# Unread TensorE products in the waits of a four-layer graph network, tanh in place of sigmoid, PSUM banks shared by two node blocks, and row products issued in another order

## The chip, the core and the metric

The kernel runs on one core of a Trainium2 chip. The metric is device microseconds of one execution; the time shown is the median of three runs. The profile is that of one further execution, taken by the hardware profiler.

## What is computed

A node table `x` of 3125 rows and 256 columns goes through four graph layers, each of the form `x = x + layer(relu(layernorm(x)))`, over the same 50000 edges (`src`, `dst`). All of it is in 32-bit floats.

```python
h = relu(layernorm(x)); x = x + L0(h)      # GIN: segment sums, product, batch norm, product, batch norm
h = relu(layernorm(x)); x = x + L1(h)      # gated: see below
h = relu(layernorm(x)); x = x + L2(h)      # GIN again, 256 -> 256 -> 256
h = relu(layernorm(x)); x = x + L3(h)      # edge network, mean over the edges of a node

# L1, end of the layer
input_gate = sigmoid(i_i + h_i)
new_gate   = tanh(i_n + h_n)
return new_gate + input_gate * (h - new_gate)

# L2
h = x + segment_sum(x[edge_col], edge_row)
h = relu(batchnorm(h @ W1 + b1)); h = relu(batchnorm(h @ W2 + b2))

# L3
feat = concat([x_i, x_j - x_i]); msg = relu(feat @ W1 + b1) @ W2 + b2
out = segment_sum(msg, tgt) / (deg + 1e-8)
```

## The kernel before

The 3125 nodes are 25 blocks of 128 rows (the last has 53). A group is four blocks, so there are seven groups; a tile of the feature-major products is 512 nodes, so there are seven tiles too. Each engine has its own straight program and they meet at semaphores; nothing is scheduled by a planner, and what stands in a program stands in the order that the code writes. PSUM has eight banks, and the function `plan` gives every stage its banks in turn: `take_bank` makes TensorE wait until the bank's last content was read (`emptied`), and `done` tells the readers (`filled`).

The sums over edges are four passes (`PASSES`, with 196 groups of 256 edges): GpSimd issues indirect loads of table rows (L828, L854), VectorE makes one-hot matrices and adds, TensorE multiplies. Between the passes stand the stages that this document is about.

**The end of the gated layer.** ScalarE forms the gates tile by tile (L1146): tanh of the second half, sigmoid of the first. GpSimd subtracts (L904, `h - new_gate`, in two halves for each tile), VectorE multiplies by the input gate (L1811, `finish`), and TensorE adds up the new row table block by block in PSUM (L2294, stage `own2`, one bank for each block: `x`, the product, and for the first three tiles the second gate). For each group VectorE then takes row statistics (L1410, L1416), ScalarE the square root (L986), VectorE the reciprocal and the offset (L1423, L1424), and ScalarE writes the normed rows (L1154, `norm_own`) and copies the sum back (L1160, `copy_own`, which frees the banks). SyncE stores the normed rows to the table (L703, L707); the third pass (the one numbered 3) may gather only when the whole table has landed. `Tm` is the normed table in SBUF, `TT` its transpose (L2042, copied by ScalarE at L1014 and VectorE at L1451).

**The second GIN layer.** `up` and `down` are its two products (L2124). After each of them VectorE ends the batch statistics, ScalarE takes the root (L1070), and then scales tile by tile (L1076); TensorE has nothing to do until the first tile is scaled.

**The rows of the last layer.** For each group: `back2` (L2057) transposes the scaled tiles back to rows, in three PSUM banks for four blocks; VectorE adds them to `x` (L1444) and takes row statistics; ScalarE norms the rows (L994); TensorE transposes them (stage `T3`, L2042); then `rows_product` (L2321) forms `q3`, a 128 by 512 product for each block, copied by ScalarE (`take_q`, L1183) and stored as `qtable`. `full_rows` (L1842) is work of VectorE between. TensorE's loop over the groups is

```python
for g in range(len(TG) + 1):
    ...
    for t in normed_rows[:2]:
        rows_product("q3", t, 2)
    if g < len(TG):
        transpose_group(3, g)
    for t in normed_rows[2:]:
        rows_product("q3", t, 2)
    if g + 2 < len(TG):
        back_rows(g + 2)
```

where `normed_rows` are the blocks of group g - 1. Then come 25 products `p3` of the same line, and the loop over edges of the last layer (L2353, L1896, L1237, L2365).

Of the kernel before, what the change touches and what calls it, by code (L numbers as in the profile page):

```python
# [72 lines left out]
FULL_T = 3  # L73
STORE2 = 2
CLEAR0 = 3000
FOLD_AT = 8
# [53 lines left out]
def gnn_kernel(nc, a, out):  # L130
# [14 lines left out]
    with ctx:  # L145
# [3 lines left out]
        def sem(name):  # L149
            return ctx.enter_context(nc.semaphore(name))  # L150
# [171 lines left out]
        ring_rows = ring_w.rearrange("p (c s) -> p c s", s=HID)  # L322
        gst = Hm[:, g0 + 4 * D:g0 + 4 * D + GST * HID].rearrange("p (q f) -> p q f", f=HID)
        own_row = acc[:, spare:spare + HID]
# [135 lines left out]
        gates_less = sem("gates_less")  # L460
        gated = sem("gated")
        sig_ready = sem("sig_ready")
        own_ready = sem("own_ready")
# [53 lines left out]
        plan("in1", 2 * NT, (6, 7))  # L517
        plan("own2", NB)
        plan("T2", 2 * len(TG))
# [18 lines left out]
        def wait_emptied(eng, stage, k):  # L538
            b, c = jobs[stage][k]
            eng.wait_ge(emptied[b], c)  # L540

        def bank(stage, k):
# [213 lines left out]
        def _(pool):  # L756
# [154 lines left out]
            b, c = jobs["own2"][FULL_T * TB - 1]  # L911
            pool.wait_ge(filled[b], c)
# [45 lines left out]
        def _(act):  # L958
# [183 lines left out]
            for n in range(NT):  # L1142
                for f, func, ready in ((1, ACT.Tanh, gates_ready), (0, ACT.Sigmoid, sig_ready)):

                    at = gates_at[f][:, blocks_in(n), :]
                    nc.scalar.activation(at, at, func).then_inc(ready, 1)  # L1146

            def norm_own(g):
                n = NB // GROUP + g + 2
                deviations(n, 4 * g, len(blocks_of(g)))  # L1150
                act.wait_ge(ln_ready, n)
                for t in blocks_of(g):
                    r = rows(t)
                    nc.scalar.activation(Tm[0:r, t, :], wait_filled(act, "own2", t)[0:r, 0:D], ACT.Relu,  # L1154
                                         bias=lnb[0:r, t:t + 1], scale=lnr[0:r, t:t + 1]).then_inc(normed, 1)

            def copy_own(g):
                for t in blocks_of(g):
                    r = rows(t)
                    nc.scalar.copy(xt[0:r, t, :], ps[bank("own2", t)][0:r, 0:D]).then_inc(emptied[bank("own2", t)], 1)  # L1160
# [27 lines left out]
            for g in range(len(TG) + 2):  # L1188
                n = NB // GROUP + len(TG) + g + 2
                products = blocks_of(g - 2)  # L1190
                if 1 <= g <= len(TG):
                    take_transpose(3, g - 1)
                for t in products[:2]:
                    take_q(t)
                if g + 2 < NT:
                    scale_tile(U_at, 2, ACT.Relu, g + 2)
                if g < len(TG):
                    deviations(n, 4 * g, len(blocks_of(g)))
                    norm_blocks(n, 4 * g, len(blocks_of(g)))
                for t in products[2:]:  # L1200
                    take_q(t)
# [66 lines left out]
        def _(dve):  # L1268
# [127 lines left out]
            def ln_rows(blocks, back):  # L1396

                stats = []
                for t in range(blocks.start, blocks.stop + 2):
                    if back not in (None, "own2") and t < blocks.stop:  # L1400
                        add_back(back, t)
                    if t - 1 in blocks:
                        r = rows(t - 1)
                        if back == "own2":
                            at = wait_filled(dve, back, t - 1)[0:r, 0:D]
# [398 lines left out]
            def finish(n):  # L1804

                dve.wait_ge(gates_less, n + 1)
                dve.wait_ge(sig_ready, n + 1)
                b = blocks_in(n)
                for k in range(2):
                    t = agg[0][:, b, k * P:(k + 1) * P]  # L1810
                    last = V.tensor_tensor(t, t, gate_at(k, b), ALU.mult)  # L1811
                last.then_inc(gated, 1)

            finish(0)
            finish(1)
# [9 lines left out]
            sum_pass(3)  # L1825
            for t in range(NB - 8, NB):
                wait_emptied(dve, "own2", t)
            gin_input("z2", eps_col[2], "up2", 2)
# [127 lines left out]
        def _(pe):  # L1956
# [93 lines left out]
            def back(st, ready, count, blocks=range(NB)):  # L2050
                for t in blocks:
# [7 lines left out]
                    done(last, st, t)  # L2059

            def drained(stage):

# [221 lines left out]
            pass_end(2)  # L2284
            pe.wait_ge(gates_kept, 2 * UNITS + 1)
            for t in range(NB):
                r, n = rows(t), t // TB
                pe.wait_ge(gated, n + 1)
                if n >= FULL_T:
                    pe.wait_ge(own_ready, n - FULL_T + 1)  # L2290
                terms = [xt[0:r, t, :], agg[0][0:r, t, 0:D]] + ([gates_at[1][0:r, t, :]] if n < FULL_T else [])
                dst = take_bank("own2", t)
                for m, term in enumerate(terms):
                    last = mm(dst[0:r, 0:D], ident[0:r, 0:r], term, start=(m == 0), stop=(m == len(terms) - 1))  # L2294
                done(last, "own2", t)
            transposes(2)
# [18 lines left out]
            back_rows(1)  # L2315

# [10 lines left out]
            for g in range(len(TG) + 1):  # L2327
# [16 lines left out]

            def spread_pair(I, g, block0):
# [77 lines left out]
```

## Time and profile before

| | us |
|---|---|
| median of three runs | 3444.51 |
| lowest and highest of them | 3443.47, 3449.2 |
| the profiled execution's own time | 3442.76 |
| its span, first to last instruction | 3441.0 |

The profile's times are microseconds from the start of the span; the profiled execution's own time is 1.76 us longer than its span. A row of the trace names the engine, the line of the kernel, the operation and its tiles, with the count, the time and, in brackets, how long the engine had been idle and what released it. TensorE's 32-bit matmul shows as two instructions in the trace, its transpose as one. In a table by stretch each row has the stretch and its length, then busy time and (x) instructions of TensorE's matmuls, its weight loads, VectorE, ScalarE and GpSimd, then PEclk, the DMA share and GB/s. PEclk is the clock that TensorE was granted, 1.00 being 2.4 GHz and 0.50 being 1.2 GHz.

### The profile page before, as it was taken

How to read it: one execution, taken by the hardware profiler on the slowest of the kernel's cores; microseconds unless marked ns; L12 is line 12 of the kernel's file. 1: busy time of each engine (PE TensorE's matmuls, PEld its weight loads, DVE VectorE, ACT ScalarE, POOL GpSimd, SP SyncE). 2: the span in 40 equal slices, each digit the busy share in tenths (PEclk: the TensorE clock that was granted, in tenths of full speed). 3: DMA queues.
4: the chain of work that ended last, by engine and by line, in shares of the span. 5: the costliest groups of instructions: out<-in, count | busy, mean ns of one | idle time of the engine just before them, and what ended most of it. 6: DMA issues, size and time to landing. Idle time of an engine off the chain costs nothing.

```text
span 3441.0 us, 54968 instructions
## 1 busy us (share of the span) xinstructions
PE 2791.8 (81%) x11378; PEld 1787.4 (52%) x11379; DVE 2152.7 (63%) x6456; ACT 1133.7 (33%) x3024; POOL 2376.1 (69%) x2460
## 2 busy tenths in 40 slices
PE   4899966666785788778999887766668999999999
PEld 2444444444444455444333335444444479999998
DVE  7999944434346555656777655444444587888884
ACT  1899910000135000000000014000003467777772
POOL 4777777777777777777777766777771066666762
PEclk6999977777797799989999998677779999999999
DMA  4000033333205334446777773333331357777774
GB/s 151 2 2 2 2 102 104 105 104 104 78 13 166 106 116 126 126 123 191 207 207 209 208 201 100 104 104 104 104 104 32 116 161 212 215 212 214 214 212 142
DMA packets 184287, 438.90 MB, mean 128 GB/s; under 512 B 53892, under 2 KB 78591, under 8 KB 184201
## 3 DMA queue, kind: packets, MB, share of 16 engines
q0 software_dynamic: 135568, 372.32, 37.8%
q1 hardware_dynamic: 48633, 65.55, 5.8%
q8 instruction: 40, 0.66, 0.1%
q14 instruction: 46, 0.38, 0.0%
HBM read 403.39 MB, written 34.24 MB: 127 GB/s over the span
## 4 chain that ended last, share of the span: by engine, by line
PE 46%; issue 15%; POOL 10%; DMA 10%; DVE 4%; ACT 2%; DVEq 1%; ACTq 0%; POOLq 0%; SPq 0%
PE psum L2084 14%; PE psum L2365 11%; PE psum L2105 7%; POOL acc L828 6%; DMA acc<-table,stg_idx 6%; PE psum L2353 6%; DMA H<-gtable,stg_idx 3%; POOL recs L804 2%; PE psum L2321 2%; PE psum L2124 1%; PE psum L2393 1%; POOL H L854 1%; PE psum L2281 1%; DVE oh L1473 1%; DVE acc L1484 1%
## 5 line engine op out<-in xcount | busy, mean ns | idle before, releaser
L828 POOL DMA_INDIRECT acc<-table,stg_idx x1170 | 1120.1, 957 | 365.5 <-issue 325.2
L2084 PE MATMUL psum<-acc,oh 128*128 x2600 | 904.4, 498 | 448.0 <-DVE oh L1473 103.6
L2084 PEld LDWEIGHTS psum<-acc,oh 128*128 128x128 f32 x2600 | 598.6, 246 | 750.7 <-issue 657.8
L1027 ACT CAST stg_idx<-rec 128x2 int32 (+1 forms) x784 | 149.1, 193 | 1768.8 <-PE psum L2084 1307.2
L1484 DVE TENSOR_TENSOR acc<-acc,psum 128x257 f32 (+1 forms) x660 | 278.6, 422 | 643.2 <-PE psum L2084 627.9
L940 POOL DMA_INDIRECT TT<-qtable,stg_row x440 | 422.1, 959 | 199.9 <-issue 163.9
L1475 DVE TENSOR_SCALAR oh<-iota,stg_lw 128x128 f32<-128x128 f32 x1320 | 405.0, 364 | 92.9 <-issue 91.7
L854 POOL DMA_INDIRECT H<-gtable,stg_idx x391 | 374.9, 959 | 119.1 <-issue 96.0
L2105 PE MATMUL psum<-H,oh 128*128 x880 | 406.5, 603 | 43.0 <-SPq L641 29.5
L2365 PEld LDWEIGHTS psum<-oh,TT 128*128 128x128 f32 x3520 | 426.4, 192 | 19.4 <-issue 0.3
L2365 PE MATMUL psum<-oh,TT 128*128 128x128 f32 x3520 | 427.9, 275 | 0.0
L804 POOL DMA_INDIRECT recs<-acc,sst_idx x290 | 300.5, 1036 | 120.6 <-issue 85.4
L2173 PE MATMUL psum<-H 125*128 125x440 bf16 x1600 | 314.3, 350 | 14.5 <-ACT H L980 13.1
L1896 DVE TENSOR_TENSOR TT<-TT,psum 128x1024 f32<-128x1024 f32 x220 | 268.3, 1219 | 81.2 <-DMA TT<-qtable,stg_row 28.7
L2105 PEld LDWEIGHTS psum<-H,oh 128*128 128x128 f32 x880 | 158.5, 190 | 281.9 <-issue 281.2
L1237 ACT ACTIVATE TT<-TT 128x1024 f32<-128x1024 f32 x220 | 233.2, 1060 | 162.0 <-DVE TT L1896 156.7
L2353 PE MATMUL psum<-PT,ohT 128*128 x880 | 258.2, 415 | 12.5 <-issue 10.7
L2173 PEld LDWEIGHTS psum<-H 125*128 125x128 f16 (+1 forms) x1600 | 142.1, 98 | 187.0 <-issue 76.5
L1903 DVE TENSOR_TENSOR H<-H,psum 128x512 f32 x220 | 150.5, 684 | 34.5 <-PE psum L2365 34.0
L1492 DVE TENSOR_TENSOR H<-H,psum 128x256 f32 x220 | 92.1, 418 | 127.7 <-PE psum L2105 126.3
L2353 PEld LDWEIGHTS psum<-PT,ohT 128*128 128x128 f32 x880 | 150.4, 191 | 34.0 <-issue 15.8
L980 ACT ACTIVATE H<-H 125x128 f16<-125x128 bf16 x400 | 154.3, 386 | 0.0
(270 smaller groups left out, 3080.4 us busy)
## 6 DMA issues: line engine op xcount, KB each, us to landing
acc<-table,stg_idx POOLq DMA_INDIRECT x1173, 2.7
TT<-loc_dram SPq DMA_DIRECT2D x22, 320.0 KB, 4.9
TT<-qtable,stg_row POOLq DMA_INDIRECT x440, 4.7
Wm<-loc_dram SPq DMA_DIRECT2D x22, 320.0 KB, 5.0
H<-gtable,stg_idx POOLq DMA_INDIRECT x391, 3.7
gtable<-H SPq DMA_DIRECT2D x24, 256.0 KB, 2.1
qtable<-H SPq DMA_DIRECT2D x24, 256.0 KB, 2.1
table<-H SPq DMA_DIRECT2D x8, 640.0 KB
```

The costliest lines, as they stand in the source:

```text
L804: pool.indirect_dma_start(out=recs_dram[k], out_offset=bass.IndirectOffsetOnAxis(ap=index, axis=0), in_=rec, in_offset=None).then_inc(sc_d ...
L828: pool.indirect_dma_start(out=dst[:, c, 0:D], out_offset=None, in_=src, in_offset=bass.IndirectOffsetOnAxis(ap=stg_idx[:, c:c + 1], axis=0 ...
L854: pool.indirect_dma_start(out=ring_rows[0:r, c, :], out_offset=None, in_=gtable, in_offset=bass.IndirectOffsetOnAxis(ap=stg_idx[0:r, c:c + ...
L940: pool.indirect_dma_start(out=hbuf[:, c, :], out_offset=None, in_=qtable, in_offset=bass.IndirectOffsetOnAxis(ap=stg_row[:, q * CH_IT + c: ...
L1475: last = V.tensor_scalar(oh[:, c, :], iota1[:, :], stg_lw[:, c, 0:1], stg_lw[:, c, wcol:wcol + 1], ALU.is_equal, ALU.mult)
L1484: V.tensor_tensor(at, at, sum_bank(j)[:, 0:w], ALU.add).then_inc(added, 1)
L1896: V.tensor_tensor(t, t, spread_banks(g), ALU.add).then_inc(joined, 1)
L2084: last = mm(sum_bank(j)[:, 0:w], oh[:, 2 * j + k, :], rows_flat[:, ds(start[j] + k * S, w)], start=(k == 0), stop=(k == 1))
L2105: last = mm(sum_bank(j)[:, 0:w], oh[:, 2 * j + h, :], rows_in[:, ds(start[j] + h * step, w)], start=(h == 0), stop=(h == 1))
L2173: last = mm(ps[k][:, 0:CHUNKS], ring[:, c, :], hi_ring[:, c, :], start=False, stop=False)
L2353: last = mm(dst[:, k, :], ohT[:, 2 * j + k, :], PTf[:, ds(block0 * (2 * HID // P) + part * HID, HID)], start=(part == 0), stop=(part == 1))
L2365: last = mm(hidden_bank(g)[:, k * P:(k + 1) * P], hbuf[:, c, k * P:(k + 1) * P], oh[:, c, :], start=(c == 2 * j), stop=(c == 2 * j + 1))
```

## The change

Six edits, all between the second and the last pass:

- ScalarE's sigmoid becomes a tanh of half the argument; VectorE forms (tanh + 1) times the difference, and TensorE multiplies that by a matrix `half` of 0.5 on the diagonal instead of the identity. VectorE makes `half` once.
- VectorE subtracts for the first tile itself; GpSimd starts at the second, and reports each of its two halves.
- Two blocks share one bank of `own2`, so the eight banks hold sixteen blocks. ScalarE copies back within the loop for the first three groups (before: five) and leaves the other four groups to the end. TensorE's product that needs the gate comes last for each block.
- `keep_busy(n, ...)` issues n products of the identity with itself, 128 columns each, into a bank that nobody reads: 7 and 6 around the first gated block, 15 after `up2`, 15 after `down2`, 5 and 5 in the second group of `back2`, 4 behind the first `T3`, 14 ahead of the last loop.
- TensorE's loop over the groups issues `back_rows(g + 1)` behind the first two row products and ahead of `T3`, instead of `back_rows(g + 2)` at the end.
- ScalarE takes the first two row products ahead of the `TT` copy instead of behind it.

```diff
-        plan("own2", NB)
+        plan("own2", -(-NB // 2))
...
-            for n in range(NT):
+            for n in range(1, NT):
                 b = blocks_in(n)
                 pool.wait_ge(gates_ready, n + 1)
                 for k in range(2):
-                    last = nc.gpsimd.tensor_tensor(agg[0][:, b, k * P:(k + 1) * P], own_at(k, n), gate_at(2 + k, b),
-                                                   ALU.subtract)
-                last.then_inc(gates_less, 1)
+                    nc.gpsimd.tensor_tensor(agg[0][:, b, k * P:(k + 1) * P], own_at(k, n), gate_at(2 + k, b),
+                                            ALU.subtract).then_inc(gates_less, 1)
...
-                for f, func, ready in ((1, ACT.Tanh, gates_ready), (0, ACT.Sigmoid, sig_ready)):
+                for f, scale, ready in ((1, 1.0, gates_ready), (0, 0.5, sig_ready)):
...
-                    nc.scalar.activation(at, at, func).then_inc(ready, 1)
+                    nc.scalar.activation(at, at, ACT.Tanh, scale=scale).then_inc(ready, 1)
...
             for g in range(len(TG)):
                 norm_own(g)
-                if g < len(TG) - 2:
+                if g < OWN_MID:
                     copy_own(g)
-            copy_own(len(TG) - 2)
-            copy_own(len(TG) - 1)
+            for g in range(OWN_MID, len(TG)):
+                copy_own(g)
...
+                for t in products[:2]:
+                    take_q(t)
                 if 1 <= g <= len(TG):
                     take_transpose(3, g - 1)
-                for t in products[:2]:
-                    take_q(t)
...
+                if n == 0:
+                    dve.wait_ge(gates_ready, 1)
+                    for k in range(2):
+                        last = V.tensor_tensor(agg[0][:, b, k * P:(k + 1) * P], own_at(k, 0), gate_at(2 + k, b), ALU.subtract)
+                    link(last)
...
-                    last = V.tensor_tensor(t, t, gate_at(k, b), ALU.mult)
+                    last = V.scalar_tensor_tensor(t, gate_at(k, b), 1.0, t, ALU.add, ALU.mult)
...
+            def keep_busy(n, st, k):
+
+                wait_emptied(pe, st, k)
+                idle = ps[bank(st, k)]
+                for _ in range(n):
+                    mm(idle[:, 0:P], ident[:, :], ident[:, :], start=True, stop=True)
...
             up("up2", "z2", W1c, 2)
+            keep_busy(15, "z2", 2 * NT - 1)
             down("down2", W2c, 2, 8 * NT)
+            keep_busy(15, "down2", 7)
...
+                if 1 <= g < len(TG) - 1:
+                    back_rows(g + 1)
                 if g < len(TG):
                     transpose_group(3, g)
+                if g == 0:
+                    keep_busy(4, "down2", 8)
                 for t in normed_rows[2:]:
                     rows_product("q3", t, 2)
-                if g + 2 < len(TG):
-                    back_rows(g + 2)
...
             drained("out3")
+
+            keep_busy(14, "T3", 2 * len(TG) - 1)
```

ScalarE's program at the end of the row norms, from the fifth of the seven groups to the indices, where L986 is the root, L1154 the normed rows, L1160 the copy back and L1027 the indices for the next pass's gathers. Before:

```order
L986 ACTIVATE lnr<-lnmv,epst 128x4
L1154 ACTIVATE H<-psum,lnb,lnr 128x256 x4
L1160 COPY x<-psum 128x256 x4
L986 ACTIVATE lnr<-lnmv,epst 128x4
L1154 ACTIVATE H<-psum,lnb,lnr 128x256 x4
L986 ACTIVATE lnr<-lnmv,epst 128x1
L1154 ACTIVATE H<-psum,lnb,lnr 53x256
L1160 COPY x<-psum 128x256 x4
L1160 COPY x<-psum 53x256
L1027 CAST stg_idx<-rec 128x2 x7
```

Now, again from the fifth group (the root is L992, the normed rows L1161, the copy L1166, the indices L1033):

```order
L992 ACTIVATE lnr<-lnmv,epst 128x4
L1161 ACTIVATE H<-psum,lnb,lnr 128x256 x4
L992 ACTIVATE lnr<-lnmv,epst 128x4
L1161 ACTIVATE H<-psum,lnb,lnr 128x256 x4
L992 ACTIVATE lnr<-lnmv,epst 128x1
L1161 ACTIVATE H<-psum,lnb,lnr 53x256
L1166 COPY x<-psum 128x256 x12
L1166 COPY x<-psum 53x256
L1033 CAST stg_idx<-rec 128x2 x7
```

Eight copies, those of the fourth and the fifth group, moved from between the groups to behind the last normed rows; the indices for the gathers now stand behind thirteen copies instead of five.

TensorE's program from the second product of the GIN layer into the loop over the groups, before (L2124 the product, L2057 `back2`, L2042 `T3`, L2321 the row products; a row counts matmuls, of which each is two instructions in the trace):

```order
L2124 MATMUL psum<-H,Wm 128x512 x24
L2124 MATMUL psum<-H,Wm 128x53 x4
L2057 MATMUL psum<-ident,acc 128x128 x16
L2042 MATMUL psum<-ident,H 128x128 x8
L2057 MATMUL psum<-ident,acc 128x128 x8
L2321 MATMUL psum<-H,TT 128x512 x4
L2042 MATMUL psum<-ident,H 128x128 x8
L2321 MATMUL psum<-H,TT 128x512 x4
L2057 MATMUL psum<-ident,acc 128x128 x8
```

And now (L2147 the product, L2073 `back2`, L2058 `T3`, L2360 the row products, L2082 the unread products):

```order
L2082 MATMUL psum<-ident 128x128 x15
L2147 MATMUL psum<-H,Wm 128x512 x24
L2147 MATMUL psum<-H,Wm 128x53 x4
L2082 MATMUL psum<-ident 128x128 x15
L2073 MATMUL psum<-ident,acc 128x128 x14
L2082 MATMUL psum<-ident 128x128 x5
L2073 MATMUL psum<-ident,acc 128x128 x2
L2082 MATMUL psum<-ident 128x128 x5
L2058 MATMUL psum<-ident,H 128x128 x8
L2082 MATMUL psum<-ident 128x128 x4
L2360 MATMUL psum<-H,TT 128x512 x4
L2073 MATMUL psum<-ident,acc 128x128 x8
```

The third group's `back2` moved from ahead of the first row products to behind them, and unread products stand in the four places where TensorE's program had only a wait.

## Rows read from the trace of the kernel before

**Rows 1.** The page: span and instructions.
```profile
span 3441.0 us, 54968 instructions
```

**Rows 2.** Busy time in two stages: gates and row norms; the third gather pass.
```profile
2061.40:2107.70 46.30, 34.15 (x145) 28.59 (x146) 29.76 (x80) 37.22 (x82) 29.38 (x20) 0.86 0.29 94
2107.70:2601.50 493.80, 327.27 (x903) 214.58 (x901) 221.01 (x708) 38.97 (x194) 374.98 (x391) 0.74 0.36 104
```

**Rows 3.** Timeline of the gates: start, time, engine, line, operation, idle time.
```profile
2061.43 1.06 ACT L1146 ACTIVATE acc<-acc 128x1024 f32<-128x1024 f32 x1 [13.83 <-DVE acc L1494]
2062.50 1.28 ACT L1146 ACT_TABLE_LOAD   x1
...
2065.88 13.11 POOL L904 TENSOR_TENSOR acc<-TT,acc 128x512 f32<-128x512 f32 x10 [1.17 <-ACT acc L1146]
...
2068.30 6.06 DVE L1811 TENSOR_TENSOR acc<-acc,H 128x512 f32<-128x512 f32 x4 [2.03 <-POOL acc L904]
```

**Rows 4.** Timeline of the row norms, to the first gather of the next pass.
```profile
2076.25 0.30 ACT L986 ACTIVATE lnr<-lnmv,epst 128x4 f32<-128x4 f32 x1
...
2089.47 1.20 ACT L1160 COPY x<-psum 128x256 f32<-128x256 f32 x4
...
2089.99 0.67 PE L2294 MATMUL psum<-x,ident 128*128 128x256 f32 x2 [1.32 <-ACT x L1160]
...
2090.54 0.32 ACT L986 ACTIVATE lnr<-lnmv,epst 128x4 f32<-128x4 f32 x1
...
2094.41 0.30 ACT L986 ACTIVATE lnr<-lnmv,epst 128x4 f32<-128x4 f32 x1
...
2101.33 0.56 ACT L1154 ACTIVATE H<-psum,lnb,lnr 53x256 f32<-53x256 f32 x1 [0.42 <-DVE lnb L1424]
...
2107.74 0.98 POOL L828 DMA_INDIRECT acc<-table,stg_idx  x1 [6.26 <-DMA table<-H]
```

**Rows 5.** TensorE's granted clock after the two batch norms' waits.
```profile
2633.00:2637.10 4.10, 0.00 (x1) 0.00 (x0) 3.19 (x10) 2.16 (x6) 0.00 (x0) 1.00 0.00 0
2637.10:2640.50 3.40, 3.34 (x4) 1.51 (x5) 0.00 (x0) 3.40 (x6) 0.00 (x0) 0.50 0.00 0
...
2664.40:2667.80 3.40, 3.07 (x13) 2.10 (x13) 2.40 (x8) 3.04 (x5) 0.00 (x0) 0.50 0.03 8
2667.80:2671.20 3.40, 0.82 (x4) 0.37 (x4) 3.00 (x14) 2.15 (x5) 0.00 (x0) 0.99 0.00 0
```

**Rows 6.** Timeline of TensorE's loop over the groups.
```profile
2664.67 3.54 PE L2057 MATMUL psum<-ident,acc 128*128 128x128 f32 x14 [4.16 <-ACT acc L1076]
...
2673.50 0.69 DVE L1451 COPY TT<-psum 128x512 f32<-128x512 f32 x1 [1.20 <-PE psum L2042]
...
2677.34 0.41 PE L2057 MATMUL psum<-ident,acc 128*128 128x128 f32 x2 [2.60 <-DVE x L1444]
...
2677.59 5.34 PE L2321 MATMUL psum<-H,TT 128*128 128x512 f32 x8
...
2692.75 1.04 PE L2042 MATMUL psum<-ident,H 128*128 128x128 f32 x8
...
2693.62 3.60 PE L2321 MATMUL psum<-H,TT 128*128 128x512 f32 x8
...
2698.96 1.04 ACT L1183 COPY H<-psum 128x512 f32<-128x512 f32 x2
...
2699.05 0.41 PE L2057 MATMUL psum<-ident,acc 128*128 128x128 f32 x2 [1.18 <-DVE x L1444]
...
2702.74 1.04 PE L2042 MATMUL psum<-ident,H 128*128 128x128 f32 x8
...
2719.91 1.04 PE L2042 MATMUL psum<-ident,H 128*128 128x128 f32 x8
```

**Rows 7.** Timeline of the last loop's first products and of one later turn.
```profile
2780.33 4.73 PE L2353 MATMUL psum<-PT,ohT 128*128 x12 [3.52 <-issue]
...
2793.17 1.95 PE L2365 MATMUL psum<-oh,TT 128*128 128x128 f32 x16
```

More of the change, by code:

```diff
@@ L74 @@
 STORE2 = 2
+OWN_MID = 3
 CLEAR0 = 3000
@@ L323, in gnn_kernel @@
         gst = Hm[:, g0 + 4 * D:g0 + 4 * D + GST * HID].rearrange("p (q f) -> p q f", f=HID)
+        half = oh[:, CH_IT - 1, :]
         own_row = acc[:, spare:spare + HID]
@@ L461, in gnn_kernel @@
         gated = sem("gated")
+        half_made = sem("half_made")
         sig_ready = sem("sig_ready")
@@ L540, in wait_emptied, with own_sum @@
             eng.wait_ge(emptied[b], c)
+        def own_sum(t):
+            return ps[bank("own2", t // 2)][0:rows(t), t % 2 * D:t % 2 * D + D]
         def bank(stage, k):
@@ L1158, in copy_own @@
                 for t in blocks_of(g):
-                    r = rows(t)
-                    nc.scalar.copy(xt[0:r, t, :], ps[bank("own2", t)][0:r, 0:D]).then_inc(emptied[bank("own2", t)], 1)
+                    last = nc.scalar.copy(xt[0:rows(t), t, :], own_sum(t))
+                    if t % 2 or t == NB - 1:
+                        last.then_inc(emptied[bank("own2", t // 2)], 1)
             for g in range(len(TG)):
                 norm_own(g)
-                if g < len(TG) - 2:
+                if g < OWN_MID:
                     copy_own(g)
-            copy_own(len(TG) - 2)
-            copy_own(len(TG) - 1)
+            for g in range(OWN_MID, len(TG)):
+                copy_own(g)
             stage_first(3)
@@ L1404, in ln_rows @@
                         if back == "own2":
-                            at = wait_filled(dve, back, t - 1)[0:r, 0:D]
+                            wait_filled(dve, back, (t - 1) // 2)
+                            at = own_sum(t - 1)
                         else:
@@ L1804, in finish @@
             def finish(n):
-                dve.wait_ge(gates_less, n + 1)
+                b = blocks_in(n)
+                if n == 0:
[3 more added lines that the diff above has]
+                    link(last)
                 dve.wait_ge(sig_ready, n + 1)
-                b = blocks_in(n)
                 for k in range(2):
+                    if n:
+                        dve.wait_ge(gates_less, 2 * n - 1 + k)
                     t = agg[0][:, b, k * P:(k + 1) * P]
-                    last = V.tensor_tensor(t, t, gate_at(k, b), ALU.mult)
+                    last = V.scalar_tensor_tensor(t, gate_at(k, b), 1.0, t, ALU.add, ALU.mult)
                 last.then_inc(gated, 1)
+            V.tensor_scalar(half, ident[:, :], 0.5, None, ALU.mult).then_inc(half_made, 1)
             finish(0)
@@ L1825, in _ @@
             sum_pass(3)
-            for t in range(NB - 8, NB):
-                wait_emptied(dve, "own2", t)
+            for p in range(NB // 2 - 7, NB // 2 + 1):
+                wait_emptied(dve, "own2", p)
             gin_input("z2", eps_col[2], "up2", 2)
@@ L2285, in _ @@
             pe.wait_ge(gates_kept, 2 * UNITS + 1)
+            keep_busy(7, "in1", 2 * NT - 1)
+            pe.wait_ge(half_made, 1)
             for t in range(NB):
                 r, n = rows(t), t // TB
-                pe.wait_ge(gated, n + 1)
                 if n >= FULL_T:
                     pe.wait_ge(own_ready, n - FULL_T + 1)
[L2291 to L2295, printed above, removed]
+                else:
+                    pe.wait_ge(gates_ready, n + 1)
+                terms = [(ident, xt[0:r, t, :])] + ([(ident, gates_at[1][0:r, t, :])] if n < FULL_T else [])
+                terms.append((half, agg[0][0:r, t, 0:D]))
+                if t % 2 == 0:
+                    take_bank("own2", t // 2)
+                for m, (by, term) in enumerate(terms):
+                    if m == len(terms) - 1:
+                        if t == 0:
+                            keep_busy(6, "in1", 2 * NT - 1)
+                        pe.wait_ge(gated, n + 1)
+                    last = mm(own_sum(t), by[0:r, 0:r], term, start=(m == 0), stop=(m == len(terms) - 1))
+                if t % 2 or t == NB - 1:
+                    done(last, "own2", t // 2)
             transposes(2)
@@ L2314, in _ @@
             back_rows(0)
-            back_rows(1)
+            second = blocks_of(1)
+            back("back2", act_ready, lambda n: 10 * NT + 2 * (n + 1), second[:3])
+            keep_busy(5, "down2", 7)
+            back("back2", act_ready, lambda n: 10 * NT + 2 * (n + 1), second[3:])
+            keep_busy(5, "down2", 7)
             def rows_product(st, t, w):
```

5 lines of the change are left out of this document (3 added, 2 removed).

## The prediction

> **What bounds the kernel now.** I read the page for the span [rows 1], then a table of busy time by stage [rows 2], then the timeline of each stage that the change touches [rows 3, 4, 6, 7] and the granted clock by stretches where TensorE had waited [rows 5]. The reader is to see three things.
>
> First, the stage from the last gate sum to the first gather of the third pass lasts 46.3 us [rows 2] and no engine fills it. It is a chain: ScalarE forms gates, VectorE multiplies, TensorE sums, and seven rounds of statistics, root, normed rows follow. Its end is the landing of the table: the last normed row is written at 2101.89 and GpSimd's first gather starts at 2107.74, released by the table's DMA [rows 4]. From then on GpSimd is the clock: 391 gathers in 493.8 us are 1.263 us each, with nothing else between [rows 2]. So what the chain gives, the pass passes on whole.
>
> Second, in the GIN layer TensorE stands idle for each batch norm: 4.10 us after the first product, 4.16 after the second [rows 5, 6]. In the stretch behind the first wait the granted clock is 0.50 and TensorE gets four instructions done in 3.40 us [rows 5], against eight in 3.60 later [rows 6].
>
> Third, in the loop over groups TensorE does most of the work, but waits once in each turn for VectorE's addition, which frees a `back2` bank: 2.60 us in the first turn, 1.18 later [rows 6]. A turn is 9.99 us, from 2692.75 to 2702.74; the last two take 17.2 together [rows 6].
>
> **The change part by part.** *Gates and row norms.* The load of a second function table between the first tanh and the first sigmoid, 1.28 us [rows 3], goes, and with it the whole row of gates moves up 1.3. For ScalarE to be what counts, VectorE must be ready by then. Before, it was last: four multiplies under GpSimd's subtractions took 6.06 us and ended at 2074.36 [rows 3]. GpSimd began its second tile at 2065.88, behind its first and behind ScalarE's late third gate; now it begins at about 2064.4 (gates come every 0.95), and each half is handed on as it ends. That brings the multiplies' end to about 2072, and ScalarE's root, at 2076.25 before [rows 4], to 2074.9. In the next rounds VectorE still works against GpSimd and I leave 0.8 of the 1.3 at the fourth root (2090.54 before). From there ScalarE is the bound: 3.87 us from the fourth to the fifth root [rows 4], of which the copies are 1.20, 1.05 net of overlap. These go from the fourth and the fifth round, 2.1 together, and the wait of 1.32 of TensorE for a bank [rows 4] goes with the shared banks. Sum 2.9; I take 2.8. Bounds: 1.3, if VectorE's rounds keep their length, and 3.5. The thirteen copies are behind the last normed row now, 3.9 us at 1.20 for four; they lie beside the 5.85 us from that row to the first gather [rows 4], so they cost nothing while the landing stays above 4. The 13 unread products lie in the wait for the first gate product. VectorE's own subtraction of the first tile, and its `half`, fall into its wait for the gates.
>
> The Trainium skill (ScalarE: Activation LUTs, What ACT_TABLE_LOAD costs) puts a switch of tables at about 2.66 us, load and drain together; the trace shows 1.28 and the next gate 0.02 behind it, and by the page's figure the sum below would be 1.4 larger.
>
> *What an unread product costs.* The trace has none; the nearest row is that of 128 by 128 matmuls of the last loop, 16 instructions in 1.95 us [rows 7], so two instructions are 0.244. Then 15 are 3.7 us, below both waits of 4.1; 5 are 1.2, 4 are 1.0, 14 are 3.4. From below it could be 0.22 (1.04 for eight transposes, tail included [rows 6]), from above 0.43, two instructions at half clock.
>
> *First batch norm.* If the products hold the clock, the next four instructions take 1.7 instead of 3.4 [rows 5]: 1.7 us, straight on the path, since TensorE's products set the end of the stage. Bounds 0 and 1.7.
>
> *Second batch norm and groups.* Before, the first row products started at 2677.59, behind the third group's `back2`, whose last block had waited until 2677.34 [rows 6]. Now they stand directly behind the first `T3` and its copies. The later copy ended at 2674.19 [rows 6]; at the full clock the transposes ahead of it are some 0.9 shorter, so they start at about 2673.2, 4.4 earlier. They then take 3.4 instead of 5.2 (3.60 against 5.34 with the tail [rows 6]): 1.7 more. Behind them `back2`, 1.2 us of instructions, comes ahead of the second `T3`. So the second `T3` is 5.0 earlier. In a full turn TensorE's own work is 0.9 for `T3`, 6.9 for four row products, 0.9 for `back2`: 8.7. The wait for VectorE's addition now falls behind row products, as the statistics it belongs to start only when `back2` does; the next thing late is the bank of the third row product, which ScalarE frees behind its normed rows, at 0.5 for each copy [rows 6]. I follow one turn and get a wait of 0.4: 9.1 instead of 10.0. That holds for two turns, 1.8; the last two are at 8.6 each already [rows 6] and I give them nothing. Sum 6.8. Bounds: 3.2, if the first turn stays at half clock and the later ones keep their 10 us, and 7.7, if TensorE never waits. The `p3` products behind only move.
>
> *Ahead of the last loop.* TensorE waits 3.52 us there, and then runs twelve instructions in 4.73 [rows 7]. The 14 unread products start when the last bank was read, up to 0.9 later, and so may outlast the wait by as much; at the full clock the first four products of the loop, which VectorE waits for, are 0.8 shorter. I take a gain of 0.3, between -0.1 and 0.8.
>
> **The sum.** 2.8 + 1.7 + 6.8 + 0.3 = 11.6 us. Against the profiled execution's 3442.76 (a span of 3441.0 and 1.76 around it) that is 3431.2; the median of the runs shown is 1.75 above it, so 3432.9 there. I forecast 3432.
>
> **The rivals.** *The transposes don't hold the clock.* In the second group only 14 unread products stand among transposes. If the clock falls there as before, `T3` and the first row products keep their half clock: 0.9 + 1.7 less, a gain of 9.0, 3435. Against it: in the stretch from 2664.40, right behind an idle one, TensorE ran transposes alone, 13 of them, at a granted 0.50, and the next stretch was granted 0.99 [rows 5]. The Trainium skill (TensorE: Matmul & The Clock Gate, Part 4: PE-mode transpose) says that transposes don't count as activity in the same way, by which this rival would be the forecast; these rows speak against it for 32-bit transposes. 0.12.
>
> *The wait only moves.* The turn stays near 10 us, because ScalarE's copies free the row products' banks as late as VectorE freed those of `back2`. For it: both hang on the same round of statistics and normed rows. Against it: of the 10 us, 1.5 must then again be idle, and I find 0.4. Gain 9.8 at most, 8 if the first turn suffers too: 3434 to 3436. 0.12.
>
> *The gathers don't start sooner*, because the indices stand behind thirteen copies and the landing becomes shorter than they are. It decides below 4 us of landing, and the trace has 5.85 [rows 4]. Gain 8.8, 3435. 0.05.
>
> *Slower: the unread products outlast the waits.* If each took 0.43, 15 would last 6.5 and overrun both waits by 2.3, 14 by 2.5, the 5 and the 4 by 1.2: 8.3 us, and the 4.6 us from the clock wouldn't come. 11.6 - 8.3 - 4.6 = -1.3: 3444 to 3446. With 53 of these products on the path the gain is gone from 0.41 on, and 0.2% are lost at 0.53. For it: the first ones may run at half clock. Against it: TensorE is at 1.00 when both waits begin [rows 5]. 0.06.
>
> *No change*: something unseen behind, such as the stores of row products, holds the end where it was. For it speaks no row; the third pass and `p3` follow their starts. 0.05.
>
> **How the numbers follow.** The forecast has 0.60: 3432. A change of 0.2%, 6.9 us, is about what a measurement of this kernel can tell from none. Adding the lower bounds gives 4.4 us, 3440 on the median's scale; adding the upper 13.7, 3429 on the profile's; a little beyond for the spread of the runs gives 3428 to 3440, which holds the forecast and three rivals. Faster than 3437.6: the forecast and the first three rivals, 0.89, less what of them falls short; 0.87. Within 0.2%: 0.08. Slower: 0.05.
>
> **What would show it.** In the changed profile: one table load less, and the root of the first group some 13.5 us behind the last gate sum instead of 14.9; the first gather 2.8 earlier against the last sum; the clock at 1.00 through the second product; the first row products directly behind the first `T3`; turns near 9.1 us, with TensorE's wait no longer put down to VectorE's addition. I am wrong if the first gather isn't earlier, if the clock is 0.50 behind a batch norm in spite of the products, or if a batch norm's wait has grown beyond 4.2 us.

## Result and the profile after

The changed kernel takes 3431.77 us (median of six runs, 3430.34 to 3432.31), the kernel before 3446.74 us in the six runs beside and ahead of them (3443.47 to 3449.20). The ratio is 0.9957, 95% interval 0.9944 to 0.997. The forecast was 3432, from a median of 3444.51.

The profiled executions differ by less than the medians, and not only in the stages of the change. The span went from 3441.0 [rows 1] to 3430.6, 10.4 us. But the first gate came at 2063.36, 1.9 later than before [rows 3], through code that is the same in both. Most of that stands in the first GIN layer: its second product took 46.19 us in this execution and 44.79 before, at a granted clock of 0.86 and 0.93 in its first half, and the first gather of the second pass is 1.39 later (1065.88 and 1064.49). From the first gate to the last product of the last loop 12.44 us are won. So stage lengths, not totals, are compared below. They are differences of start times in the timelines:

| stage | before | after | change | forecast |
|---|---|---|---|---|
| first gate to first gather of the third pass | 46.31 | 43.12 | -3.19 | -2.8 |
| first gather to the end of `up2` | 525.26 | 525.05 | -0.21 | 0 |
| `down2` | 23.36 | 21.70 | -1.66 | -1.7 |
| first `back2` to second `T3` | 18.11 | 13.14 | -4.97 | -5.0 |
| second to last `T3` (five turns) | 44.97 | 42.72 | -2.25 | -1.8 |
| last `T3` to first product of the last loop | 52.58 | 53.29 | +0.71 | up to +0.9 |
| first to last L2353 (now L2396) | 603.47 | 602.61 | -0.86 | -0.8 |

The page of the changed kernel:

```profile
span 3430.6 us, 55240 instructions
```

Its timeline of the gates and row norms (columns as in [rows 3, 4]):

```profile
2063.36 1.06 ACT L1152 ACTIVATE acc<-acc 128x1024 f32<-128x1024 f32 x1 [13.74 <-DVE acc L1503]
2064.32 1.04 ACT L1152 ACTIVATE H<-H 128x1024 f32<-128x1024 f32 x1
...
2066.39 13.38 POOL L911 TENSOR_TENSOR acc<-TT,acc 128x512 f32<-128x512 f32 x10 [9.55 <-ACT acc L1152]
...
2068.13 5.99 DVE L1826 SCALAR_TENSOR_TENSOR acc<-H,acc 128x512 f32<-128x512 f32 x4 [1.05 <-POOL acc L911]
...
2075.47 1.28 ACT L992 ACT_TABLE_LOAD   x1
2076.76 0.30 ACT L992 ACTIVATE lnr<-lnmv,epst 128x4 f32<-128x4 f32 x1
...
2091.34 0.32 ACT L992 ACTIVATE lnr<-lnmv,epst 128x4 f32<-128x4 f32 x1
...
2094.20 0.30 ACT L992 ACTIVATE lnr<-lnmv,epst 128x4 f32<-128x4 f32 x1 [0.16 <-DVE lnmv L1425]
...
2100.03 0.56 ACT L1161 ACTIVATE H<-psum,lnb,lnr 53x256 f32<-53x256 f32 x1 [0.43 <-DVE lnb L1433]
2100.50 3.57 ACT L1166 COPY x<-psum 128x256 f32<-128x256 f32 x13
2103.91 0.80 ACT L1033 CAST stg_idx<-rec 128x2 int32<-128x2 f32 x7
...
2106.48 0.98 POOL L835 DMA_INDIRECT acc<-table,stg_idx  x1 [8.93 <-DMA table<-H]
```

Set against [rows 3, 4], each time less that of its first gate: the second gate follows without a load; the four multiplies take as long as before but end at 10.8 instead of 12.9; the first root stands at 13.40 instead of 14.82; from the fourth to the fifth root it takes 2.86 instead of 3.87. The last normed row is there at 2100.59 and the gather follows 5.89 later, released by the table; the copies and indices are done 1.8 us ahead of it.

TensorE's granted clock in the waits and behind them (columns as in [rows 5]), and its timeline:

```profile
2631.40:2635.50 4.10, 3.54 (x32) 3.35 (x30) 3.25 (x10) 2.16 (x6) 0.00 (x0) 1.00 0.00 0
2635.50:2639.00 3.50, 3.32 (x8) 1.63 (x9) 0.00 (x0) 3.50 (x6) 0.00 (x0) 1.00 0.00 0
...
2664.80:2668.20 3.40, 2.71 (x24) 2.39 (x23) 3.00 (x14) 2.37 (x5) 0.00 (x0) 1.00 0.00 0
2668.20:2671.60 3.40, 3.40 (x20) 2.46 (x20) 1.96 (x9) 2.46 (x5) 0.00 (x0) 1.00 0.03 5
```

```profile
2631.36 3.58 PE L2082 MATMUL psum<-ident 128*128 128x128 f32 x30
2635.68 21.70 PE L2147 MATMUL psum<-H,Wm 128*128 128x512 f32 x56 [0.74 <-ACT H L1082]
...
2661.53 0.87 PE L2073 MATMUL psum<-ident,acc 128*128 128x128 f32 x6 [0.74 <-ACT acc L1082]
...
2668.03 1.06 PE L2058 MATMUL psum<-ident,H 128*128 128x128 f32 x8 [0.20 <-issue]
2668.93 1.06 PE L2082 MATMUL psum<-ident 128*128 128x128 f32 x8
2669.93 3.67 PE L2360 MATMUL psum<-H,TT 128*128 128x512 f32 x8
...
2674.67 1.04 PE L2058 MATMUL psum<-ident,H 128*128 128x128 f32 x8
...
2683.40 0.41 PE L2073 MATMUL psum<-ident,acc 128*128 128x128 f32 x2 [0.17 <-DVE x L1453]
2683.64 1.04 PE L2058 MATMUL psum<-ident,H 128*128 128x128 f32 x8
...
2767.57 3.36 PE L2082 MATMUL psum<-ident 128*128 128x128 f32 x28 [1.11 <-DVE rec L1901]
2770.68 2.09 PE L2396 MATMUL psum<-PT,ohT 128*128 x8
```

The clock is 1.00 where it was 0.50 [rows 5]: eight instructions of `down2` stand in a stretch of 3.50 us, where four stood in 3.40. The 15 unread products fill the first wait but for 0.74. The first row products stand 8.40 behind the first `back2` instead of 12.92 [rows 6]. A turn is 8.97 instead of 9.99, and of the wait of 1.18 for VectorE's addition 0.17 is left.

### The profile page after: what moved, and what is told of

Its sections match the earlier page's. It is cut to its first block, busy times and chain, and to the rows that moved or that the text cites. A ratio compares the mean times of both kernels' runs of the same rounds, so it can differ in the third digit from the quotient of the medians.

```text
span 3430.6 us, 55240 instructions
## 1 busy us (share of the span) xinstructions
PE 2802.1 (82%) x11520; PEld 1798.9 (52%) x11521; DVE 2152.3 (63%) x6459; ACT 1133.3 (33%) x3023; POOL 2376.3 (69%) x2458
## 4 chain that ended last, share of the span: by engine, by line
PE 47%; issue 14%; DMA 9%; POOL 8%; DVE 4%; ACT 2%; DVEq 1%; ACTq 0%; POOLq 0%; SPq 0%
PE psum L2107 13%; PE psum L2408 11%; PE psum L2128 7%; POOL acc L835 7%; PE psum L2396 6%; DMA acc<-table,stg_idx 5%; PE psum L2147 4%; DMA H<-gtable,stg_idx 3%; PE psum L2360 1%; PE psum L2436 1%; PE psum L2304 1%; POOL H L861 1%; DVE oh L1482 1%; DVE acc L1493 1%; DVEq L554 1%
## 5 line engine op out<-in xcount | busy, mean ns | idle before, releaser
L1033 ACT CAST stg_idx<-rec 128x2 int32 (+1 forms) x784 | 149.2, 193 | 1770.5 <-PE psum L2107 1312.5
L2396 PE MATMUL psum<-PT,ohT 128*128 x880 | 256.8, 413 | 9.5 <-issue 8.0
L2396 PEld LDWEIGHTS psum<-PT,ohT 128*128 128x128 f32 x880 | 149.4, 190 | 29.7 <-issue 11.8
L986 ACT ACTIVATE H<-H 125x128 f16<-125x128 bf16 x400 | 154.3, 386 | 0.0
```

Source lines behind the costliest of these rows:

```text
L2396: last = mm(dst[:, k, :], ohT[:, 2 * j + k, :], PTf[:, ds(block0 * (2 * HID // P) + part * HID, HID)], start=(part == 0), stop=(part == 1))
```

## The experiments

In each kernel of the study the counts that ScalarE and TensorE load and wait on are bounded from below, which they aren't in the changed kernel; the first and the ninth kernel are controls with that alone. Kernels 2 to 8 are set against the first control, the last three against the second. The kernel before took 3445.34 us (median) beside the first four, 3450.49 (one run) beside the next four and 3447.73 beside the last four. Totals in brackets are single runs; the stages are those of the table above, and a turn is that from the second to the third `T3`. Ahead of each result stands what was expected of the run; its "theory" and its "rivals" are meant below.

| kernel | total, us (runs) | gate to gather | `down2` | `back2` to second `T3` | a turn |
|---|---|---|---|---|---|
| control, asserted | 3439.26 (11) | 43.14 | 21.70 | 13.14 | 8.98 |
| no unread products | 3446.61 (11) | 43.13 | 23.83 | 16.20 | 8.98 |
| old order | 3444.36 (11) | 43.06 | 21.70 | 15.55 | 9.98 |
| old gates | 3441.40 (11) | 46.33 | 21.70 | 13.14 | 8.98 |
| none in the groups | [3442.50] | 43.10 | 21.70 | 16.62 | 8.98 |
| sigmoid | [3438.93] | 44.21 | 21.70 | 13.14 | 8.98 |
| copies for five groups | [3443.11] | 45.05 | 21.70 | 13.13 | 8.98 |
| 30 in each wait | [3443.23] | 43.10 | 21.59 | 13.09 | 8.99 |
| control, 16 bits | 3434.51 (5) | 43.11 | 21.70 | 13.14 | 8.98 |
| none at the gates | [3432.41] | 43.13 | 21.70 | 13.14 | 8.98 |
| GpSimd first | [3437.29] | 43.61 | 21.70 | 13.13 | 8.98 |
| more of them | 3434.94 (5) | 43.14 | 21.70 | 13.13 | 8.98 |

The four stages of this table, where an edit doesn't touch them, repeat to within 0.1 us, while single totals differ by several: so a single profile settles such a stage, and several runs are needed for a total. A gather pass doesn't repeat like that: from the first gather to the end of `up2` it took from 524.88 (sigmoid) to 527.16 us (GpSimd first).

**Control with asserted bounds.**

```diff
-                skip_runtime_bounds_check_because="counted from the sorted edges")[1]
+                skip_runtime_bounds_check_because=None if held else "counted from the sorted edges")[1]
```

> The changed kernel with nothing but a bound asserted on the counts that ScalarE and TensorE load and then wait on; every other kernel of the study has the same bound, so this one is what they are compared with. Theory: the passes are paced by GpSimd's gathers, so the assertions cost nothing: 3432 us, first gather of the third pass 43.1 us behind the first gate. Rival: assertions lie between TensorE's products in the passes and lengthen them: 3434 or more, and then the stages of this study still keep their lengths.

3439.26 us, ratio to before 0.9982 (0.9973 to 0.9991). The rival holds: the first gate came at 2069.15, 5.8 later than in the changed kernel. The stages of the change kept their lengths; the third pass with `up2` took 526.12 instead of 525.05.

**Without the unread products.** The calls with 15, 15, 5, 5, 4 and 14 are gone.

```diff
-            keep_busy(15, "z2", 2 * NT - 1)
...
-            keep_busy(15, "down2", 7)
...
-            keep_busy(14, "T3", 2 * len(TG) - 1)
```

> The changed kernel without the 58 unread products of the GIN layer, the groups and the last loop (the 13 at the gates stay). Theory (the clock pays, as in the sum): the first products of down2 run at 0.50, +1.7; T3 and the first row products of the second group fall back to half clock, +2.6; the last loop gives and takes the same, 0. Sum +4.3 against the control, the first gather unchanged. Rival one (what counts is order, and transposes hold the clock by themselves in the groups): +1.7 alone, all of it in down2. Rival two (unread products cost what they bring): within 0.5 of the control.

+7.35 in the medians; ratio to before 1.0002 (0.9993 to 1.0011), apart from the control's. The theory holds, but its sum of 4.3 was too low: 2.13 in `down2`, 3.06 up to the second `T3`, and in the last loop, which now starts 0.7 earlier, 2.62 more from its first to its last product of that line (L2396 in the control, L2388 here). The table by stretch and the timeline show the clock:

```profile
2643.00:2646.40 3.40, 3.21 (x4) 1.51 (x5) 0.00 (x0) 3.40 (x6) 0.00 (x0) 0.50 0.00 0
2646.40:2649.80 3.40, 3.40 (x8) 1.37 (x7) 0.00 (x0) 3.40 (x6) 0.00 (x0) 0.83 0.02 5
...
2671.00:2674.40 3.40, 3.17 (x14) 2.15 (x14) 2.68 (x10) 2.94 (x5) 0.00 (x0) 0.56 0.00 0
2674.40:2677.80 3.40, 0.76 (x4) 0.20 (x3) 3.00 (x13) 2.37 (x5) 0.00 (x0) 0.94 0.00 0
...
2681.20:2684.60 3.40, 3.40 (x5) 1.35 (x4) 1.60 (x4) 2.66 (x5) 0.00 (x0) 0.50 0.00 0
```

```profile
2643.19 23.83 PE L2147 MATMUL psum<-H,Wm 128*128 128x512 f32 x56 [4.15 <-ACT H L1082]
...
2680.23 6.07 PE L2356 MATMUL psum<-H,TT 128*128 128x512 f32 x8 [0.83 <-issue]
```

The clock is low behind each wait, and the first row products, 3.67 in the changed kernel, take 6.07. How much a fall costs differs by execution, for the same wait and the same code. `down2` takes 23.83 here and took 23.36 before, and its second stretch is granted 0.83 here and 0.99 in the trace of before. The last loop is 2.6 longer here than with the products, and was 0.86 longer before.

**TensorE's order of before.** All unread products stay. ScalarE, too, takes the first two row products behind the `TT` copy again, so what is measured is the order of both engines.

```diff
-                if 1 <= g < len(TG) - 1:
-                    back_rows(g + 1)
                 if g < len(TG):
                     transpose_group(3, g)
...
+                if g + 2 < len(TG):
+                    back_rows(g + 2)
```

> The changed kernel with TensorE's loop over the groups and ScalarE's first two row products back in the order of before; all unread products stay. Theory (the order gives most of the groups' gain): the first row products come behind the third group's back2 again, 2.4 later at the second T3, and turns are 10.0 instead of 9.0, 2.2 more up to the p3 products. Sum +4.6 against the control. Rival (with the clock held, the order is worth little): turns stay below 9.5 and the sum is below +2.

+5.1 in the medians, +2.41 at the second `T3` and +2.33 in the turns, as the theory had them. Its timeline has the two waits of before again:

```profile
2678.05 0.41 PE L2073 MATMUL psum<-ident,acc 128*128 128x128 f32 x2 [2.75 <-DVE x L1453]
2678.29 3.60 PE L2360 MATMUL psum<-H,TT 128*128 128x512 f32 x8
...
2688.02 0.41 PE L2073 MATMUL psum<-ident,acc 128*128 128x128 f32 x2 [1.17 <-DVE x L1453]
```

**Gates of before.** The kernel before with the edits of the GIN layer, the groups and the last loop (the diff of this document without its hunks on the gates, the shared banks and the copies). Against the changed kernel, the line of the gates reads:

```diff
-                for f, scale, ready in ((1, 1.0, gates_ready), (0, 0.5, sig_ready)):
+                for f, func, ready in ((1, ACT.Tanh, gates_ready), (0, ACT.Sigmoid, sig_ready)):
```

> The kernel before with the edits of the GIN layer, the groups and the last loop alone; gates, shared banks and copies are those of before. Theory (the third pass passes on whole what the chain of gates and row norms gives): from the first gate to the first gather 46.3 instead of 43.1, and +3.2 against the control in the total. Rival (the gates' gain is swallowed later, as the pass or up2 waits for something else): the first gather is later by 3.2, but the total by less than 1.5.

The first gather is 3.19 later behind the gate. No later stage of the change gives it back, and the third pass (525.66, in the control 526.12) differs by less than passes do anyway. The medians differ by 2.1, but runs of this kernel spread from 3439.05 to 3445.57, so the totals can't tell 2.1 from 3.2; the stages decide for the theory.

```profile
2067.66 1.06 ACT L1146 ACTIVATE acc<-acc 128x1024 f32<-128x1024 f32 x1 [14.16 <-DVE acc L1494]
2068.73 1.28 ACT L1146 ACT_TABLE_LOAD   x1
...
2113.99 0.98 POOL L828 DMA_INDIRECT acc<-table,stg_idx  x1 [6.29 <-DMA table<-H]
```

**No unread products in the groups.**

```diff
-            keep_busy(5, "down2", 7)
...
-                    keep_busy(4, "down2", 8)
```

> The control without the 14 unread products among the transposes of the second group (5, 5 and 4); the 15 behind each product and the 14 ahead of the last loop stay. Theory (transposes with gaps between them don't hold the clock): as in the kernel without fillers, T3 of the first group and the first row products fall to 0.50, and from the first back2 to the second T3 it takes 16.1 instead of 13.1 us, +3.0; all else as in the control. Rival one (the 15 products ahead, and the transposes, hold it): 13.1 to 13.6. Rival two (they cost their own time): shorter than 13.1.

+3.48: the theory, and a little more. The 15 products ahead don't carry the clock over the gaps between the transposes:

```profile
2668.40:2671.80 3.40, 2.50 (x14) 1.44 (x14) 2.82 (x11) 2.88 (x5) 0.00 (x0) 1.00 0.00 0
2671.80:2675.20 3.40, 0.85 (x3) 0.51 (x4) 3.00 (x15) 2.37 (x5) 0.00 (x0) 0.64 0.00 0
2675.20:2678.60 3.40, 2.57 (x9) 1.85 (x9) 1.50 (x7) 2.19 (x4) 0.00 (x0) 0.50 0.00 0
```

**Sigmoid.** VectorE adds 0 instead of 1, and the matrix `half` has 1 instead of 0.5, so that the result is the same.

```diff
-                    nc.scalar.activation(at, at, ACT.Tanh, scale=scale).then_inc(ready, 1)
+                    nc.scalar.activation(at, at, (ACT.Sigmoid, ACT.Tanh)[f], scale=scale).then_inc(ready, 1)
```

> The control with the sigmoid back on ScalarE (VectorE adds 0 instead of 1, the matrix is 1 instead of 0.5, so the same is computed), all else of the gates as changed. Theory: one table load of 1.28 us returns behind the first tanh, all behind it moves, GpSimd's subtractions too: first gate to first gather 44.4 instead of 43.1, +1.3. Rival (the load hides in the wait for GpSimd, as VectorE is late anyway): below +0.5. Upper rival (two loads, one for each change of function): +2.6.

+1.07, near the theory. The load moves the first root by 1.42 (to 14.82, as before), of which 0.3 is given back at once: ScalarE then waits 0.90 instead of 1.20 for VectorE's offset.

**Copies back within the loop for five groups.**

```diff
-OWN_MID = 3
+OWN_MID = 5
```

> The control with ScalarE's copies back of the fourth and the fifth group within the loop again, as before the change; banks stay shared. Theory (ScalarE is the bound from the fourth root on): each set of four copies adds 0.9 to 1.05 ahead of the next root, first gate to first gather 45.0 to 45.2 instead of 43.1, +1.9 to +2.1. Rival (the copies fill ScalarE's waits of 0.4 for VectorE's offsets): +1.0 or less.

+1.91, the lower end of the theory. The fifth root stands behind a set of copies again:

```profile
2102.66 1.20 ACT L1166 COPY x<-psum 128x256 f32<-128x256 f32 x4
2103.70 0.36 ACT L992 ACTIVATE lnr<-lnmv,epst 128x4 f32<-128x4 f32 x1
...
2117.16 0.98 POOL L835 DMA_INDIRECT acc<-table,stg_idx  x1 [10.86 <-DMA table<-H]
```

**Thirty unread products in each wait.**

```diff
-            keep_busy(15, "z2", 2 * NT - 1)
+            keep_busy(30, "z2", 2 * NT - 1)
...
-            keep_busy(15, "down2", 7)
+            keep_busy(30, "down2", 7)
```

> The control with 30 unread products instead of 15 behind each product of the GIN layer. Theory (a product costs 0.239 us, the wait covers 4.15): TensorE is busy for 7.2 us, so each gap grows from 4.15 to 7.2, +3.0 twice, +6.1 in all, and the clock stays at 1.00 through both. Rival (products beyond the wait overlap with the ones that are needed): gaps below 5, +1.5 in all at most.

Both waits grow from 4.15 to 6.60, +4.9 together. The theory's mechanism holds and its price was too high: the products start 0.222 apart, so 30 take 6.7.

```profile
2636.78 6.93 PE L2082 MATMUL psum<-ident 128*128 128x128 f32 x60
2643.54 21.59 PE L2147 MATMUL psum<-H,Wm 128*128 128x512 f32 x56
```

**Control with 16-bit counts.**

```diff
+            if held:
+                tab = tab.bitcast(mybir.dt.uint16).rearrange("p (n h) -> p n h", h=2)[:, :, 0]
```

> The changed kernel with the counts that are waited on read as their low 16 bits, which can't be negative, so that no assertion is needed. It is the control of this call. Theory (the first control lost its 7 us to the assertions, as its passes were longer by 5 and its stages were not): 3432 us, as the changed kernel. Rival (the bound itself or the chip lengthens the passes): 3437 or more.

3434.51 us, ratio to before 0.9961 (0.9948 to 0.9975), against 0.9957 for the changed kernel: the bound costs nothing that shows, so what the first control had lost, it lost to the assertions. The first gate stands at 2062.84 again.

**None at the gates.**

```diff
-            keep_busy(7, "in1", 2 * NT - 1)
...
-                            keep_busy(6, "in1", 2 * NT - 1)
```

> The second control without the 13 unread products at the gates. Theory (they bring nothing there, as the forecast costed them: TensorE has time until VectorE's statistics): from the first gate to the first gather 43.1 us, within 0.2, though the clock falls to 0.50. Rival (at half clock TensorE's first sums come late for VectorE's statistics): +1 to +3 us.

0.0: the theory. The clock falls, and nobody waits for what is late:

```profile
2064.40:2067.80 3.40, 1.86 (x6) 1.35 (x7) 2.55 (x4) 3.40 (x4) 1.49 (x1) 0.71 0.00 0
2067.80:2071.20 3.40, 3.40 (x10) 2.68 (x9) 3.17 (x3) 3.40 (x5) 3.40 (x4) 0.50 0.00 0
```

**GpSimd takes the first tile.** VectorE no longer subtracts it.

```diff
-            for n in range(1, NT):
+            for n in range(NT):
```

> The second control with GpSimd subtracting the first tile too, as before the change (each half still reported). Theory: GpSimd starts 2.0 earlier with one tile of 2.6 more, so its later tiles are 0.65 late; the second and third round, which wait for it, pass that on: first gate to first gather +0.6. Rival one (the first root is set by ScalarE's gates, and the later rounds by its copies): 0. Rival two (VectorE waits for each tile): +2 or more.

+0.50, near the theory. GpSimd ends its pieces later, and six multiplies of VectorE lie under them at 1.5 each:

```profile
2068.08 8.98 DVE L1823 SCALAR_TENSOR_TENSOR acc<-H,acc 128x512 f32<-128x512 f32 x6 [2.18 <-POOL acc L914]
```

**More of them.** This looked for a still faster kernel.

```diff
             up("up0", "z0", W1a, 4)
+            keep_busy(21, "z0", 2 * NT - 1)
             down("down0", W2a, 4, 0)
+            keep_busy(21, "down0", 7)
...
-            keep_busy(14, "T3", 2 * len(TG) - 1)
+            keep_busy(10, "T3", 2 * len(TG) - 1)
```

> The second control with two more groups of unread products: 21 behind each product of the first GIN layer (whose waits are 5.72 and 5.34 us and whose second product ran 44.6 to 46.2 us), and 10 instead of 14 ahead of the last loop. Theory (the same gain in the first layer as in the second, and it is on the path): the second product takes 43.4 us, 1.2 to 2.8 less; the back transposes behind it 0 to 0.7 less; the last loop starts 0.7 earlier at the same clock. Sum -2.0 to -3.5 against the control. Rival (GpSimd's records set the time of the first gather of the second pass): the product is shorter, but the first gather isn't earlier, and the sum is -0.7.

3434.94 against the control's 3434.51: the rival. The second product of the first layer does take 43.19 instead of 44.94 and the transposes 13.81 instead of 14.14. But the first gather of the second pass comes at 1065.66, in the control at 1065.60. The layer's first product had ended 0.85 later in this execution (977.76 and 976.91); counted from there, TensorE's transposes of the normed rows begin 2.08 earlier and the gather 0.79. In the control the gather waits for the table; here GpSimd's own queue, the records of L814, has only just ended. The control, then this kernel:

```profile
1063.09 0.97 POOL L814 DMA_INDIRECT recs<-acc  x1 [0.30 <-issue]
1065.60 0.98 POOL L838 DMA_INDIRECT acc<-table,stg_idx  x1 [1.55 <-DMA table<-H]
...
1064.39 0.97 POOL L814 DMA_INDIRECT recs<-acc  x1 [0.51 <-issue]
1065.66 0.98 POOL L838 DMA_INDIRECT acc<-table,stg_idx  x1 [0.30 <-issue]
```

Ten products ahead of the last loop can't be read: VectorE held up the `p3` products ahead of them by 1.2 us in this execution. No kernel of the study beats the changed one.

## Why the prediction came out

**Gates and row norms, 2.8 forecast, 3.19 measured.** The mechanism held: the load goes, and from the fourth root on ScalarE's copies were the bound. The terms were a little off: of the load I left 0.8 at the fourth root, and 1.13 was left (29.11 to 27.98 behind the gate); the copies were put at 2.1, and undoing them alone gives 1.91. VectorE's own first tile is worth 0.50; undone alone, the three give 3.48 together, and all edits of the gates undone at once 3.19, so they overlap a little. The shared banks were not undone alone; what they are worth by themselves no run shows. That the 13 products are worth nothing held too. The late copies lie beside the landing as forecast, and the third pass passed the 3.19 on.

The Trainium skill (ScalarE: Activation LUTs, What ACT_TABLE_LOAD costs) puts a switch at about 2.66 us with its drain; here the load is 1.28, the next function follows 0.01 behind it, and one such load costs 1.07 on the path. The measurement decides.

**An unread product, 0.244 forecast, 0.222 measured**, from the starts of the thirty. So the rival in which they outlast the waits was far off; 0.74 of each wait is left.

**First batch norm, 1.7 forecast, 1.66 measured**, by the clock alone: without the products it is 23.83, 2.13 more, so the upper bound of 1.7 was that of one execution.

**First turn, 5.0 forecast, 4.97 measured** (the terms given for it, 4.4 and 1.7 less 1.2, make 4.9); the first row products came 4.52 earlier, for 4.4. The order alone gives 2.41 of it with the clock held (old order). The clock gives 3.06 to 3.48 in the new order, and 2.56 in the old one (18.11 before, 15.55 with all products). So the two parts aren't simply added: the new order has more to lose by a low clock.

**Later turns, 1.8 forecast, 2.25 measured. Here a step missed.** I wrote that TensorE would wait 0.4 for the bank of the third row product, which ScalarE frees, and no longer for VectorE. The rows show no wait for ScalarE; what is left is 0.17 for VectorE's addition at the end of each `back2`, so the sign that this wait would go didn't come. And three turns got shorter (0.99, 1.01 and 0.23), where I counted two: the 8.6 that I took for each of the last two was the mean of 9.21 and 7.96, and the first of them still had a wait of 0.40 for VectorE.

**Ahead of the last loop, 0.3 forecast, 0.15 measured**: 0.71 late, 0.86 won back. Without the products the loop started 0.69 earlier and took 2.62 longer, so what they bring there differs by execution, and no run settles it.

**The rivals.** That transposes don't hold the clock was priced at 2.6. What the runs show is narrower: with 14 unread products among the transposes the clock is 1.00, without them it falls and costs 3.48. But it falls in the gaps. Where 14 transposes follow closely, a stretch granted 0.56 is followed by one at 0.94 (without the unread products), as 0.50 by 0.99 in [rows 5]. The Trainium skill (TensorE: Matmul & The Clock Gate, Part 4: PE-mode transpose) says that transposes don't count as activity in the same way; for these 32-bit ones the rows speak against it. That the wait only moves fell with 8.97 for a turn; that the gathers are held by the copies fell with 5.89 against 4.1.

**The total.** 11.6 forecast, 12.44 in the stages; the difference is mostly the gates and the later turns, which were put too low. The medians moved by 15.0, with an interval from 10.3 to 19.3; that they moved by more than the stages isn't explained by any row here and lies within the spread of the kernel before. That 3432 lies within 0.3 us of the median is in part luck: the three runs it was counted from had a median 2.2 below that of all six, and the medians moved by 3.4 more than the sum.

## What to carry to other kernels

A clock that falls in a wait is paid for behind the wait, and only where the next products are on the path: the same cure gave 1.7 us at one batch norm, nothing at the gates, where VectorE and GpSimd set the time, and no gain in the total in the first layer, where GpSimd's records let through less than half of what TensorE won. Fill the gaps between short bursts as well as the long waits, and count what a filler costs against the wait that is left. For an effect below one per cent, compare the lengths of short stages between fixed rows of the profile: here they repeat to 0.1 us where totals differ by several and gather passes by two.

## What the runs showed of the hardware beside

Asserting the bounds of the counts that two engines load and wait on cost some 7 us (ratios to before of 0.9982 and 0.9961), most of it in the gather passes ahead of the gates (first gate at 2069.15 and at 2062.84; in the seven kernels with assertions besides the control from 2067.33 to 2072.11, in the others from 2061.43 to 2065.74); reading the same counts as 16 bits cost nothing that shows. The second product of the first GIN layer, the same code in all executions and behind a wait of 5.72 us, took from 44.62 to 46.21 us, and 43.19 where unread products filled the wait. Two of VectorE's multiplies took 1.28 together beside GpSimd's memset (at 2088.34 in the changed kernel), and 1.5 each beside its subtractions.
